# Merged scan and feed-forward stage: products of the states summed in pairs on DVE, or all sixteen on PE

### What is the reference?

```python
def _L0_attn_ref(x, W_xproj, W_dt, b_dt, A_log):      # x: (8, 1024, 128) f32
    xp = x @ W_xproj
    Bm = xp[..., :STATE]                               # STATE = 16
    Cm = xp[..., STATE:2 * STATE]
    dt = jax.nn.softplus(xp[..., 2 * STATE:] @ W_dt + b_dt)
    A = -jnp.exp(A_log)
    A_bar = jnp.exp(A[None, None] * dt[:, :, None, :])
    Bu = Bm[:, :, :, None] * dt[:, :, None, :] * x[:, :, None, :]
    ...                                                # h = A_bar * h + Bu, over the tokens
    y = jnp.einsum('bsn,sbnd->bsd', Cm, h_all)         # the sum over the 16 states
    return y

def _L0_ffn_ref(x, w1_w, w1_s, w2_w, w2_s, h1_w, h1_s, h2_w, h2_s, w3_w, w3_s):
    h = jax.nn.silu(_tlin(x, w1_w, w1_s)) * _tlin(x, w2_w, w2_s)
    h = jax.nn.gelu(_tlin(h, h1_w, h1_s), approximate=False)
    h = jax.nn.gelu(_tlin(h, h2_w, h2_s), approximate=False)
    return _tlin(h, w3_w, w3_s)
```

### Which lines change?

DVE no longer adds the products in pairs, and the pair buffers are gone. PE takes each of the sixteen products of a block by itself, in the places where it took the eight pairs, two in place of one. The buffers of the products grow from four to eight, and GpSimd's product k now waits for PE's sum of product k - 8 in place of DVE's pair.

```diff
-INJECTS, STATES, READS, PAIRS, ROWS = 4, 4, 4, 4, 6
+INJECTS, STATES, READS, ROWS = 4, 4, 8, 6
...
-        read, pair = sb("read", [D, READS, T]), sb("pair", [D, PAIRS, T])
+        read = sb("read", [D, READS, T])
...
-        SUMS = N // 2
+        SUMS = N
...
             def summed(j, p):
                 g = SUMS * j + p
-                pe.wait_ge(s_pair, g + 1)
-                nc.tensor.matmul(p_y[:, :], centre[:, :], pair[:, g % PAIRS, :], start=False,
+                pe.wait_ge(s_read, g + 1)
+                nc.tensor.matmul(p_y[:, :], centre[:, :], read[:, g % READS, :], start=False,
                                  stop=(p == SUMS - 1)).then_inc(s_sum, 1)
...
             for i in range(-2, NB + 1):
                 f, c, q = real(i), real(i + 1), real(i + 2)
                 if c:
-                    summed(i + 1, 1)
+                    summed(i + 1, 2)
+                    summed(i + 1, 3)
...
                 if c:
-                    summed(i + 1, 2)
+                    summed(i + 1, 4)
+                    summed(i + 1, 5)
...
                     if c and m < 3:
-                        summed(i + 1, 3 + m)
+                        summed(i + 1, 6 + 2 * m)
+                        summed(i + 1, 7 + 2 * m)
...
                     if c and m < 2:
-                        summed(i + 1, 6 + m)
+                        summed(i + 1, 12 + 2 * m)
+                        summed(i + 1, 13 + 2 * m)
...
                 if q:
                     centred_x(i + 2)
                     summed(i + 2, 0)
+                    summed(i + 2, 1)
...
                 if k >= READS:
-                    pool.wait_ge(s_pair, (k - READS) // 2 + 1)
+                    pool.wait_ge(s_sum, k - READS + 1)
                 nc.gpsimd.tensor_tensor(read[:, k % READS, :], state[:, k % STATES, :], brow[:, k % ROWS, 1, :],
                                         ALU.mult).then_inc(s_read, 1)
...
-            def paired(g):
-                dve.wait_ge(s_read, 2 * g + 2)
-                if g >= PAIRS:
-                    dve.wait_ge(s_sum, g - PAIRS + 1)
-                nc.vector.tensor_tensor(pair[:, g % PAIRS, :], read[:, 2 * g % READS, :], read[:, (2 * g + 1) % READS, :],
-                                        ALU.add).then_inc(s_pair, 1)
-
...
-                if k and n % 2 == 0:
-                    paired((k - 2) // 2)
                 beside(j, n)
-            paired(NB * SUMS - 1)
```

More of the change, by code:

```diff
@@ L112, in scan_and_ffn @@
             sem("a_" + n) for n in ("proj", "bcf", "low", "z", "abs", "exp", "ln", "dt", "dtx"))
-        s_inj, s_decay, s_state, s_carry, s_read, s_pair, s_sum = (
-            sem("a_" + n) for n in ("inj", "decay", "state", "carry", "read", "pair", "sum"))
+        s_inj, s_decay, s_state, s_carry, s_read, s_sum = (
+            sem("a_" + n) for n in ("inj", "decay", "state", "carry", "read", "sum"))
         s_sq1, s_var1, s_log1, s_rstd1, s_y1 = (sem("a_" + n) for n in ("sq1", "var1", "log1", "rstd1", "y1"))
```

### What does the profiler show before the change?

How to read it: one execution, slowest core, us unless ns; L and a number is a source line. 1 busy time by engine, 2 the same in 40 slices (tenths; PEclk the granted TensorE clock), 3 DMA queues, 4 the chain that set the end, 5 groups by cost and what they waited for, 6 DMA issues and landing times. The chain is left out here.

```text
span 2427.5 us, 51964 instructions
## 1 busy us (share of the span) xinstructions
PE 1821.4 (75%) x20272; PEld 1023.1 (42%) x20272; DVE 1588.8 (65%) x2206; ACT 889.5 (37%) x1318; POOL 1153.8 (48%) x748
## 2 busy tenths in 40 slices
PE   3488899888998888867777764675899772989920
PEld 1133333333333333333444443564565360678820
DVE  4888888888888887057777782475455428334435
ACT  2255555555555554354444420011323430212211
POOL 6999999999999998000000000010233101710055
PEclk9699999999999999989888975698888855999965
DMA  7555555655566653004433353465111020169933
GB/s 245 146 145 145 143 144 143 144 142 144 145 145 144 146 143 94 16 11 125 95 89 89 89 141 64 143 218 158 18 18 17 1 111 26 52 204 291 289 100 98
DMA packets 307964, 292.60 MB, mean 121 GB/s; under 512 B 148127, under 2 KB 215904, under 8 KB 307680
## 3 DMA queue, kind: packets, MB, share of 16 engines
q1 hardware_dynamic: 285138, 264.79, 41.1%
q10 hardware_dynamic: 17038, 13.08, 1.7%
q0 software_dynamic: 5632, 12.59, 1.6%
HBM read 226.44 MB, written 55.57 MB: 116 GB/s over the span
## 5 line engine op out<-in xcount | busy, mean ns | idle before, releaser
L468 POOL TENSOR_TENSOR read<-state,brow 128x512 f32<-128x512 f32 x256 | 476.1, 1860 | 1.8 <-DVE state L497 1.8
L448 POOL TENSOR_TENSOR inject<-brow,dtx 128x512 f32<-128x512 f32 x256 | 453.8, 1773 | 9.0 <-DMA brow<-row_scratch 9.0
L508 DVE TENSOR_TENSOR pair<-read 128x512 f32<-128x512 f32 x128 | 220.6, 1723 | 141.0 <-POOL read L468 141.0
L497 DVE TENSOR_TENSOR_SCAN state<-decay,inject 128x512 f32<-128x512 f32 x128 | 260.8, 2044 | 10.4 <-POOL inject L448 10.2
L497 DVE TENSOR_TENSOR_SCAN state<-decay,carry,inject 128x512 f32<-128x512 f32 x128 | 260.8, 2052 | 0.2 <-issue 0.2
L213 PE MATMUL p_hid<-act,h 128*128 128x512 f32 x512 | 243.6, 622 | 0.0
L1186 POOL MEMSET sflip<- 128x256 f32 x1 | 0.3, 311 | 491.6 <-POOLq L687 491.6
L223 PE MATMUL p_hid<-gate,h 128*128 128x512 f32 x512 | 231.4, 596 | 0.0
L175 PE MATMUL p_y<-pair,centre 128*128 128x512 f32 x256 | 143.3, 652 | 84.0 <-DVE pair L508 83.8
L2057 POOL DMA_INDIRECT G<-result_scratch,POS x64 | 67.4, 1053 | 209.5 <-PEq L2040 190.3
L329 ACT ACTIVATE decay<-dt,negA 128x512 f32<-128x512 f32 x256 | 162.9, 708 | 9.7 <-DVE dt L482 9.5
(11 more groups left out here) (260 smaller groups left out, 3407.6 us busy)
## 6 DMA issues: line engine op xcount, KB each, us to landing
brow<-row_scratch SPq DMA_DIRECT2D x256, 512.0 KB, 4.8
wts<-in_experts SPq DMA_DIRECT2D x96, 384.0 KB, 4.2
scan_in<-record_scratch SPq DMA_DIRECT2D x32, 768.0 KB, 4.3
record_scratch<-rec SPq DMA_DIRECT2D x8, 2560.0 KB, 12.1
slot_scratch<-zeros SPq DMA_DIRECT2D x12, 512.0 KB, 5.9
xin<-slot_scratch SPq DMA_DIRECT2D x96, 64.0 KB, 4.1
result_scratch<-ys ACTq DMA_DIRECT2D x96, 64.0 KB, 3.9
upper_scratch<-upper SPq DMA_DIRECT2D x32, 128.0 KB, 3.3
```

Source lines behind the costliest of these rows:

```text
L448: nc.gpsimd.tensor_tensor(inject[:, k % INJECTS, :], brow[:, k % ROWS, 0, :], dtx[:, k // N % 2, :], ALU.mult).then_inc(s_inj, 1)
L468: nc.gpsimd.tensor_tensor(read[:, k % READS, :], state[:, k % STATES, :], brow[:, k % ROWS, 1, :], ALU.mult).then_inc(s_read, 1)
L497: nc.vector.tensor_tensor_scan(state[:, k % STATES, :], decay[:, n, :], inject[:, k % INJECTS, :], first, ALU.mult, ALU.add).then_inc(s_st ...
L508: nc.vector.tensor_tensor(pair[:, g % PAIRS, :], read[:, 2 * g % READS, :], read[:, (2 * g + 1) % READS, :], ALU.add).then_inc(s_pair, 1)
```

### What were the times without the change?

| | |
|---|---|
| median of three runs | 2426.7 us (2423.73 to 2429.8) |
| the profiled execution's own time | 2429.5 us |
| its span | 2427.5 us |
| granted TensorE clock, mean | 0.87 of full speed |
| merged stage | from the start to about 960 us with a scan, then the last feed-forward parts |
| busy over the whole span | PE 75%, DVE 65%, ACT 37%, POOL 48% |

### What did the forecast say?

PE was taken to bind at 56.8 us a block: 27 us from fifteen blocks, plus 3.6 us from the first, less about 4 us for new waits, 27 us off 2427.5. Forecast 2399 us, range 2382 to 2425.

### Did it help?

The kernel now needs 1.6% less time.

| | before | after |
|---|---|---|
| median | 2427.95 us (2423.73 to 2429.8, 4 runs) | 2389.68 us (2386.91 to 2394.6, 4 runs) |
| ratio | | 0.9843, 95% interval 0.9825 to 0.9861 |
| span of the profiled execution | 2427.5 us | 2387.5 us |
| last normalization of the stage starts | 1021.5 us | 985.9 us |
| mean granted TensorE clock | 0.87 | 0.888 |

The kernel became 38 us faster. In the two profiled executions the stage ends 35.6 us earlier.

A forecast was written before the change was run, and what follows sets the result against it.

The forecast's parts named there:

- GpSimd is held up by DVE's pair: In the stage's blocks, DVE's pair stretches GpSimd's next product from 1.26 to 1.71 us, eight times, 3.6 us a block.
- PE becomes the narrowest engine: In fifteen blocks where feed-forward and scan overlap, PE's 132 passes need 56.8 us, against GpSimd's 55.0 us without pairs.
- PE's waits for DVE's gate products close: In the stage, PE arrives later at the gate products, so its waits and the low-clock stretches should close.
- The strongest rival: PE keeps 3.6 us of gate-product waits a block: block 60.4 us, kernel 2450 us; slower was given 0.15.
- 15 x (58.6 - 56.8) = 27 us: Fifteen blocks of the stage each fall from GpSimd's 58.6 us to PE's 56.8 us, gaining 27 us.
- 3.6 us for the first block: The first block, with no feed-forward beside it, gains 3.6 us.
- 4 us for new waits: New waits at the hand-overs between PE, ACT and DVE take back about 4 us.
- Eight buffers leave GpSimd room: In the stage, eight product buffers leave GpSimd enough room for the order of sums; no separate size given.

### Why was the prediction right, and where it was off by 9 us?

**The main cause.** Adding the products in pairs on DVE held up GpSimd, the engine that paced the stage. Without the pairs a block in the middle of the stage fell from 58.76 us to PE's 56.65 us. Over all fifteen intervals between the blocks' variance matmuls that was 2.05 us on average, and the first block gave 4.8 us: 35.6 us by the end of the stage. The kernel went from 2427.95 to 2389.68 us. With an addition of two idle tiles put back on DVE, whose result nobody used, the kernel took 2434.7 us, so neither the buffers nor the dependencies made the gain; with a fill of zeros at the same place, behind the same wait, it took 2397.5 us, so it is mostly not DVE's place in the order either. What is left is that the addition reads operands from SBUF beside GpSimd. Two things are not shown: how much of the addition's 0.69 us of its own, against the fill's 0.485, matters, and whether one operand in place of two would do the same.

**GpSimd is held up by DVE's pair, 0.45 us at a time: right.** The forecast took it from products of 1.71 in place of 1.26 us and gave 3.6 us a block. With the pairs gone and PE kept at its old amount of work (half of the sum over the states left out), GpSimd set the pace at 55.15 us a block, 3.6 us under 58.76. In the kernel after, too, GpSimd's first six intervals took 54.8 to 55.4 us. The pair itself shows the other half of the collision: undisturbed it took 0.69 us, at the median 1.74. By the Trainium skill, "SBUF — State Buffer", section "Who interferes with whom", a DVE instruction with two SBUF inputs contends with a GpSimd instruction that reads SBUF, while one with at most one SBUF input, outside the two-port modes, does not. For the addition of two tiles the traces agree: it took 1.74 us and lengthened the product behind it to 1.71 us. For the fill, which reads nothing, they agree in part: it took 0.485 us all 128 times, and 87 products around a fill kept 1.27 us, but 25 products that began within 0.03 us of a fill took 2.60 to 2.66 us, with the next scan ahead of them.

**PE becomes the narrowest engine at 56.8 us in fifteen blocks: right for thirteen of the fifteen intervals.** 132 passes at 0.429 us are 56.65 us, PE was busy for all 378 us from 476 to 854 us, and with half of the sums left out the kernel took 2372.8 us, 17 less. So of the 3.6 us that GpSimd gave up in a block, PE's added work let only 2.1 through. The first of the fifteen intervals has only 108 passes; there GpSimd stayed the narrowest, and it gained 5.1 us. The last has 128 and gained 0.2.

**PE's waits for DVE's gate products close, and with them the low clock: right, but the reason given, that PE comes later, is half of it.** They were 23.2 us in the 378 us and are gone from the view of waits. With PE's full work but DVE's additions kept, 9.2 us of them were left; with PE's old work and no additions, 3.2 us. So DVE coming earlier closes them as well. The mean granted clock in that stretch went from 0.96 to 1.00: before, PE stood idle for 2.95 us until 528.7 us and had 0.50 of the full clock from 529.4 to 532.6 us; after, it stayed at 2.4 GHz. The strongest rival, that these waits stay and a block takes 60.4 us, failed on this: PE arrives at the gate products later than DVE, and it is DVE that waits (45.4 us).

**The sum was 9 us short, by three terms.** The forecast was 15 x (58.6 - 56.8) = 27 us, plus 3.6 us for the first block, less 4 us for new waits: 26.6 us. First, the block: 58.6 us was a mean with a short first interval (56.6 us; the other fourteen 58.7), and PE's 56.65 us was rounded up to 56.8, so the difference of the two steady paces is 2.1 us and not 1.8. By the variance matmul of each block the fifteen intervals gave 30.8 us, 3.8 more than forecast: 5.1 in the first, 25.5 in the thirteen in the middle, 0.2 in the last. Second, the first block gave 4.8 us, 1.2 more. Third, the 4 us deducted for new hand-over waits, an estimate that nothing in the kernel before measured, were not there: PE had no gap. Together 27 + 3.6 - 4 + 9 = 35.6 us, what the stage gained. The medians differ by 38.3 us, 2.7 more, and the time behind the stage varies by more than this between kernels that are alike there (1401.6 to 1409.5 us).

**Eight buffers leave GpSimd room: true, but not needed.** With four, the kernel took 2392.6 us, the same within the interval. GpSimd waited 16.5 us in 378 for a sum; beside a full PE and with eight buffers it stood idle for 28.

### What carries over to other kernels?

An operation on an engine that is not full can still be what a full engine waits for: compare the duration of the paced engine's operations with and without a neighbour (here 1.26, 1.71 and 2.19 us) and price the removal by the difference, not by the removed operation's own time. Then take the larger of the two needs that are left, the relieved engine's (55.15 us) and the loaded one's (132 passes x 0.429 us), since the gain ends at the first that is reached. Count a period between two equal instructions in the middle of the stage, not from its first to its last.

### What was not expected of the hardware?

A DVE instruction of the same tile size, place and wait, but without operands to read, ran beside GpSimd's products at a constant 0.485 us, where the addition took 0.69 to 1.75 us. It was still not always free for GpSimd: the 25 products that began within 0.03 us of such a fill took 2.60 to 2.66 us, 0.4 us more than behind a scan alone. And the collision costs the paced engine less than the other's operation lasts: 0.45 us for an addition that lasts 0.69 us alone, 0.92 us (2.18 against 1.26) for a scan whose shortest records in the traces are 1.15 to 1.23 us.

TensorE could be filled completely: 882 matmul passes in 378 us, each with its own weight load beside the matmul before, at a granted clock of 1.00, while it waits on semaphores of the three other engines.
